# Cross-attention: rough scores over 64 rows in the two row halves of the array, with operands laid out anew

## The chip, the cores and the metric

The kernel runs on one core of a Trainium2 chip. The metric is the device time of one execution in microseconds. The kernel before takes 4041.8 us, the median of 3 runs (4040.86 to 4047.03).

## What is computed

A decoder layer on x of shape 16 x 224 x 512 with a context of 16 x 750 x 512: self-attention, cross-attention, a quantised feed-forward part. The change touches the cross-attention alone:

```python
q = (latent @ wq.T).reshape(B, S_q, H, D)       # H = 16, D = 64, S_q = 224
k = (inputs @ wk.T).reshape(B, S_kv, HK, D)     # HK = 4, S_kv = 750
v = (inputs @ wv.T).reshape(B, S_kv, HK, D)
q = rmsnorm(q, q_norm_w)
k = rmsnorm(k, k_norm_w)
...
scores = jnp.einsum('bkgqd,bksd->bkgqs', q, k)
attn = jax.nn.softmax(scores.astype(jnp.float32), axis=-1).astype(q.dtype)
out = jnp.einsum('bkgqs,bksd->bkgqd', attn, v)
```

## The kernel before

The stages follow each other: self-attention, the query projection, cross-attention, feed-forward. In cross-attention (`cross_attention`, from line 941) a batch has 8 units of two heads each, and 16 batches make 128 units. Four heads, so two units, share one key head j = u // 2.

A unit has two passes over the scores. The rough pass finds each query's maximum: for each of its two heads and two halves of 112 queries (s = 0 to 3, `rough_scores`, line 1232) TensorE multiplies the queries by all 750 keys in two products, 512 and 238 columns wide (line 1239), into the two PSUM banks of `max_bank`, and VectorE reduces the 750 columns to one negated maximum (`maximum`, line 1424). There is one `max_bank`, so the next rough product waits for the reduce. After the fourth, TensorE spreads the maxima over the columns (`spread_max`, line 1246) and VectorE copies the rounded queries into `q_max` (line 1429) and writes the shift into four rows under them (line 1431). The exact pass (`scores`, line 1249) makes the scores transposed, keys on partitions, six tiles of 125 keys by 448 queries: line 1256 multiplies `k_high` by `qs`, line 1257 adds `k_low` times `q_max`. ScalarE takes the exponent (line 1332), and TensorE weighs the values with it in plain fp32 (line 1268), which the trace shows as two records a product.

Numbers are split in a high part, rounded to fp32r, and a low part, the rest. `qs` holds a query's high part in rows 0 to 63 and its low part in rows 64 to 127; `k_high` holds a key's high part twice; `k_low` holds the low part in rows 0 to 63 and ones in the four rows below. So both rough and first exact product contract over 128 rows, and give key high times (query high + query low).

The keys' transposes come as six pieces a batch (`turn_k`), the queries' as eight (`turn_q`). ScalarE rounds them (`high_k`, line 1318, `high_q`, line 1325), VectorE takes the rests (`low_k`, line 1410, `low_q`, line 1417).

The order of the work on each engine is written out by hand: `ORDER` (line 1051) gives a unit's steps, the same for all engines, where m is a rough pass step of the next unit, s an exact score tile, w a weighing of values, n a part of the quotient, x the spread and shift, p a place for a piece of `PIECES` (projection of context, transposes, output product). Each engine walks through it and takes its own part, and semaphores tie them together.

Elsewhere, self-attention weighs its values with four products side by side in four column strips of 32 (lines 475 and 478, one strip for each head), between full products.

## Time and profile before

| | us |
|---|---|
| median of 3 runs | 4041.8 |
| profiled execution | 4043.78 |
| its span, first to last instruction | 4041.7 |
| TensorE busy | 3396.4 (84%) |
| VectorE busy | 2612.8 (65%) |
| ScalarE busy | 1969.0 (49%) |
| first rough product starts | 1288.4 |
| last rough product starts | 3041.9 |

The mean granted clock of TensorE is 0.919 of full speed. The groups of the page are summed by line; a matmul's duration in them reaches into the next one's, because matmuls are pipelined, so that in a dense stretch the distance of two starts tells what a product takes. "Idle before" names the engine and line whose semaphore came last; "issue" stands where the engine waited for nothing that the profile shows.

### The profile page before, as it was taken

What the parts mean: (1) busy time and instruction counts of PE and PEld (TensorE: products, weight loads), DVE (VectorE), ACT (ScalarE), POOL (GpSimd) and SP (SyncE); (2) the same over time, 40 slices, a digit from 0 to 9 for tenths busy, and PEclk for the clock granted to TensorE, in tenths of its full rate; (3) what the DMA queues carried; (4) which work ended last, traced back from release to release, by engine and by line L of the source; (5) the groups of instructions that cost most, each with busy time, mean ns of one, the idle gap of its engine ahead of it and who ended that gap; (6) DMA issues with size and microseconds to landing.
All of it is one profiled execution on the core that took longest, in us unless ns stands there. A gap on an engine that the chain in (4) does not pass through costs nothing. (4 is left out here: it accounts for less than half of the span.)

```text
span 4041.7 us, 55012 instructions
## 1 busy us (share of the span) xinstructions
PE 3396.4 (84%) x15392; PEld 2469.0 (61%) x15392; DVE 2612.8 (65%) x4511; ACT 1969.0 (49%) x4273; POOL 555.3 (14%) x526
## 2 busy tenths in 40 slices
PE   2788778786894999999999999999994799992399
PEld 2666666665673666666666666666652688772287
DVE  5666666664663766666666666666676665777853
ACT  2444444443453544444444455444443333776763
POOL 2222222221241110111000011011100110000000
PEclk9888888887896999999999999999996899996699
DMA  1000000000333111111111111111103445678874
GB/s 56 19 28 14 28 28 27 28 14 23 112 122 87 32 37 40 42 35 42 40 40 35 40 31 41 34 42 36 42 16 140 154 147 184 242 276 314 307 256 161
DMA packets 289056, 342.82 MB, mean 85 GB/s; under 512 B 137760, under 2 KB 162336, under 8 KB 287776
## 3 DMA queue, kind: packets, MB, share of 16 engines
q1 hardware_dynamic: 284608, 320.40, 25.1%
q0 software_dynamic: 4320, 20.97, 1.3%
q8 instruction: 49, 0.80, 0.1%
q14 instruction: 79, 0.65, 0.1%
HBM read 228.04 MB, written 113.25 MB: 84 GB/s over the span
## 5 line engine op out<-in xcount | busy, mean ns | idle before, releaser
L1268 PE MATMUL b_pv<-b_expo,b_v 125*128 125x448 f32 x1536 | 697.1, 546 | 0.0
L1424 DVE TENSOR_REDUCE b_neg_max<-b_max 112x1 fp32r<-112x750 f32 x512 | 480.3, 938 | 326.1 <-PE b_max L1239 320.1
L1332 ACT ACTIVATE b_expo<-b_score 125x448 f32<-125x448 f32 x768 | 415.1, 541 | 543.2 <-PE b_score L1257 410.6
L1256 PE MATMUL b_score<-b_qs,b_k_high 128*125 128x448 f32 x768 | 454.9, 592 | 28.1 <-DVE b_q_max L1431 27.8
L1239 PE MATMUL b_max<-b_k_high,b_qs 128*112 128x512 f32 (+1 forms) x1024 | 293.8, 368 | 14.5 <-DVE b_neg_max L1424 14.0
L1268 PEld LDWEIGHTS b_pv<-b_expo,b_v 125*128 125x128 f32 x1536 | 260.1, 192 | 64.0 <-issue 29.0
L1257 PE MATMUL b_score<-b_q_max,b_k_low 68*125 68x448 f32 x768 | 285.2, 371 | 0.0
L532 ACT ACTIVATE a_prob<-a_prob,a_neg_max 112x112 f32<-112x112 f32 (+1 forms) x512 | 215.4, 422 | 123.2 <-DVE a_neg_max L644 123.2
L67 PE MATMUL d_prod<-f_wd_high,f_d_ot_high 128*128 128x512 f32 x336 | 132.8, 395 | 139.2 <-DVE f_d_ot_low L2323 139.2
L1256 PEld LDWEIGHTS b_score<-b_qs,b_k_high 128*125 128x125 f32 x768 | 144.4, 188 | 149.4 <-issue 115.0
L1239 PEld LDWEIGHTS b_max<-b_k_high,b_qs 128*112 128x112 f32 x1024 | 168.2, 180 | 93.6 <-DVE b_neg_max L1424 47.3
L698 POOL TENSOR_TENSOR a_prob<-a_prob,a_inv_total 112x448 f32<-112x448 f32 (+1 forms) x128 | 164.6, 1307 | 421.4 <-DVE a_inv_total L649 421.4
L67 PE MATMUL b_piece<-b_wkv_high,b_cpair_high 128*125 128x512 f32 x384 | 184.1, 480 | 40.6 <-POOL b_cpair_low L1490 37.5
L541 ACT ACTIVATE a_early<-a_turn 112x448 f32<-112x448 f32 x128 | 69.5, 544 | 267.2 <-PE a_turn L461 266.7
L1257 PEld LDWEIGHTS b_score<-b_q_max,b_k_low 68*125 68x125 f32 x768 | 146.5, 191 | 86.8 <-issue 84.6
L1490 POOL TENSOR_TENSOR b_cpair_low<-b_craw,b_cpair_high 128x500 fp32r<-128x500 f32 x96 | 121.8, 1275 | 545.9 <-ACT b_cpair_high L1296 544.9
L1496 POOL TENSOR_TENSOR b_square<-b_kv 125x256 f32<-125x256 f32 x96 | 60.0, 625 | 989.9 <-ACT b_kv L1303 989.9
L1907 ACT ACTIVATE f_g_out<-g_prod 128x512 f32<-128x512 f32 x168 | 99.9, 595 | 175.5 <-PE g_prod L69 174.3
L67 PE MATMUL a_shared<-a_wqkv_high,a_xnt_high 128*112 128x512 f32 x384 | 159.1, 414 | 7.7 <-DVE a_rot_b L603 5.6
L67 PE MATMUL a_score<-a_kpad_high,a_qt_high 128*112 128x448 f32 x192 | 94.8, 494 | 81.8 <-DVE a_kpad_low L621 81.8
L1303 ACT ACTIVATE b_kv<-b_piece 125x512 f32<-125x512 f32 x96 | 57.3, 597 | 217.1 <-PE b_piece L69 217.1
L67 PEld LDWEIGHTS d_prod<-f_wd_high,f_d_ot_high 128*128 128x128 f32 x336 | 63.4, 189 | 157.1 <-DVE f_d_ot_low L2323 144.5
(296 smaller groups left out, 8580.8 us busy)
## 6 DMA issues: line engine op xcount, KB each, us to landing
b_q<-qn SPq DMA_DIRECT2D x512, 56.0 KB, 2.0
b_craw<-in_ctx_t_dram SPq DMA_DIRECT2D x96, 250.0 KB, 2.7
gate<-f_g_out SPq DMA_DIRECT2D x84, 256.0 KB, 2.0
f_g_in<-gate SPq DMA_DIRECT2D x42, 512.0 KB, 4.0
up<-f_g_out SPq DMA_DIRECT2D x84, 256.0 KB, 2.3
f_o_u<-up SPq DMA_DIRECT2D x42, 512.0 KB, 9.1
f_d_p<-gated SPq DMA_DIRECT2D x72, 256.0 KB, 4.3
f_d_u<-up SPq DMA_DIRECT2D x72, 256.0 KB, 4.7
```

Source lines behind the costliest of these rows:

```text
L67: pe.matmul(out, sh, mh, start=start, stop=False)
L532: act.activation(prob[g][:, h, c], prob[g][:, h, c], ACT.Exp, bias=neg_max[:, q, h:h + 1], scale=SCALE, accum_out=total[:, q, h:h + 1]).th ...
L541: act.activation(early[:, 2 * n:2 * n + 2, :], bank[0:TQ, 0:2 * SEQ].rearrange("p (h k) -> p h k", h=2), ACT.Copy).then_inc(early_done, 1)
L698: pool.tensor_tensor(pr[:, :, c0:c1], pr[:, :, c0:c1], inv_total[:, q, :, None].broadcast_to([TQ, GH, c1 - c0]), ALU.mult).then_inc(prob_d ...
L1239: m = pe.matmul(max_bank[0:TQ, c0:c1], qs[:, h, q * TQ:(q + 1) * TQ], k_high[:, j, c0:c1], start=True, stop=True)
L1256: pe.matmul(bank, k_high[:, j, cols], qs[:, 2 * u:2 * u + 2, :].rearrange("p h t -> p (h t)"), start=True, stop=False)
L1257: pe.matmul(bank, k_low[:, j, cols], q_max[u % 2][:, :, :].rearrange("p h t -> p (h t)"), start=False, stop=True).then_inc(score_done, 1)
L1268: pe.matmul(pv_bank[u % 2][:, 0:2 * SEQ], v[:, t, j // 2, pair_, :].rearrange("p a d -> p (a d)"), expo[place(u, t)][:, :], start=t == 0, ...
L1332: act.activation(expo[place(u, t)][:, :], score_bank[t % 2][0:CW, 0:2 * SEQ], ACT.Exp).then_inc(exp_done, 1)
L1424: dve.tensor_reduce(neg_max[:, s:s + 1], max_bank[0:TQ, 0:CTX], AX.X, ALU.max, negate=True).then_inc(max_done, 1)
L1490: pool.tensor_tensor(cpair[n % 2][1][:, :, :], craw[n % 2][:, :, :], bits(cpair[n % 2][0][:, :, :]), ALU.subtract).then_inc(c_low, 1)
L1907: act.activation(out[n % 4][:, :], prod_bank[n % 4][:, :], ACT.Copy).then_inc(copied, 1)
```

## The change

The operands are laid out so that each row half of the array holds something complete:

| tile | rows 0 to 63 | rows 64 to 127 |
|---|---|---|
| `q_twice` (was `qs`) | query high | query high |
| `q_max` | shift in rows 0 to 3, else 0 | query low |
| `k_split` (was `k_high`) | key high | key low |
| `k_max` (new; was `k_low` in part) | ones in rows 0 to 3, else 0 | key high |

A rough step is now two products of 376 columns (`ROUGH`), each over 64 rows: rows 0 to 63 with keys 0 to 375 and rows 64 to 127 with keys 374 to 749, into two banks. They give key high times query high, without the query's low part. The reduce reads the two blocks of 376. The exact scores are `k_split` times `q_twice` and `k_max` times `q_max`, both over 128 rows, with the same sum as before. The rounding of a key piece becomes two activations of 64 rows each, and the copy of the queries into `q_max` goes, with its wait; `q_max` now has place for all heads. In the built program the two rough products lie at row positions 0 and 64 of 64-row tiles, and every other product of the stage is where it was.

```diff
--- before.py
+++ after.py
@@ -935,7 +935,7 @@
 CW = 125
 CT = CTX // CW
 KVW = KVH * XD
-KROWS = XD + 4
+ROUGH = 376
 
 
 def cross_attention(nc, ident, ctx_t, qn, x1, wkv_t, wo_t, norm_w, x2, NB=BATCH):
@@ -979,12 +979,12 @@
         square = sb("square", [CW, KVH, XD])
         mean_sq = sb("mean_sq", [CW, CT * KVH])
         k_root, newton = sb("k_root", [CW, CT * KVH]), sb("newton", [CW, CT * KVH])
-        k_high = sb("k_high", [P, KVH, CTX], F32R)
-        k_low = sb("k_low", [KROWS, KVH, CTX], F32R)
+        k_split = sb("k_split", [P, KVH, CTX], F32R)
+        k_max = sb("k_max", [P, KVH, CTX], F32R)
         v = sb("v", [CW, CT, 2, 3, XD])
         q2 = [sb(f"q2_{i}", [TQ, NQ, 2, 2, XD]) for i in range(4)]
-        qs = sb("qs", [P, XH, SEQ], F32R)
-        q_max = [sb(f"q_max{i}", [KROWS, 2, SEQ], F32R) for i in range(2)]
+        q_twice = sb("q_twice", [P, XH, SEQ], F32R)
+        q_max = sb("q_max", [P, XH, SEQ], F32R)
         neg_max = sb("neg_max", [TQ, 4], F32R)
         eye4 = sb("eye4", [TQ, 4, TQ], F32R)
         own_tile = sb("own_tile", [4, 4, TQ])
@@ -1235,8 +1235,10 @@
                 pe.wait_ge(qt_low, at(b, 8, u + 1))
                 pe.wait_ge(kt_high, at(b, 6, 3 * (j // 2) + 3))
                 wait(pe, max_done, at(b, 32, 4 * u + s))
-                for c0, c1 in ((0, 512), (512, CTX)):
-                    m = pe.matmul(max_bank[0:TQ, c0:c1], qs[:, h, q * TQ:(q + 1) * TQ], k_high[:, j, c0:c1], start=True, stop=True)
+                for i, keys in enumerate((k_split, k_max)):
+                    r = slice(i * XD, (i + 1) * XD)
+                    m = pe.matmul(max_bank[0:TQ, 512 * i:512 * i + ROUGH], q_twice[r, h, q * TQ:(q + 1) * TQ],
+                                  keys[r, j, i * (CTX - ROUGH):i * (CTX - ROUGH) + ROUGH], start=True, stop=True)
                 m.then_inc(rough_done, 1)
 
             def spread_max(b, u, _):
@@ -1253,9 +1255,10 @@
                 pe.wait_ge(kt_low, at(b, 6, 3 * (j // 2) + 3))
                 wait(pe, exp_done, at(b, 48, 6 * u + t - 1))
                 bank = score_bank[t % 2][0:CW, 0:2 * SEQ]
-                pe.matmul(bank, k_high[:, j, cols], qs[:, 2 * u:2 * u + 2, :].rearrange("p h t -> p (h t)"), start=True, stop=False)
-                pe.matmul(bank, k_low[:, j, cols], q_max[u % 2][:, :, :].rearrange("p h t -> p (h t)"), start=False,
-                          stop=True).then_inc(score_done, 1)
+                for i, (keys, queries) in enumerate(((k_split, q_twice), (k_max, q_max))):
+                    m = pe.matmul(bank, keys[:, j, cols], queries[:, 2 * u:2 * u + 2, :].rearrange("p h t -> p (h t)"),
+                                  start=i == 0, stop=i == 1)
+                m.then_inc(score_done, 1)
 
             def weigh_values(b, u, t):
 
@@ -1315,14 +1318,17 @@
                 act.wait_ge(kt_done, at(b, 6, n + 1))
                 if n % 3 == 0:
                     wait(act, score_done, at(b - 1, 48, 24 * half + 24))
-                act.activation(k_high[:, 2 * half:2 * half + 2, 2 * c * CW:2 * (c + 1) * CW],
-                               piece_bank[BANK[("kt", n)]][:, 0:4 * CW].rearrange("p (j t) -> p j t", j=2), ACT.Copy,
-                               scale=k_weight[:, 0:1]).then_inc(kt_high, 1)
+                for i, keys in enumerate((k_split, k_max)):
+                    r = slice(i * XD, (i + 1) * XD)
+                    m = act.activation(keys[r, 2 * half:2 * half + 2, 2 * c * CW:2 * (c + 1) * CW],
+                                       piece_bank[BANK[("kt", n)]][r, 0:4 * CW].rearrange("p (j t) -> p j t", j=2), ACT.Copy,
+                                       scale=k_weight[r, 0:1])
+                m.then_inc(kt_high, 1)
 
             def high_q(b, n):
                 act.wait_ge(qt_done, at(b, 8, n + 1))
                 wait(act, score_done, at(b - 1, 48, 6 * n + 6))
-                act.activation(qs[:, 2 * n:2 * n + 2, :], piece_bank[BANK[("qt", n)]][:, 0:2 * SEQ].rearrange("p (h t) -> p h t", h=2),
+                act.activation(q_twice[:, 2 * n:2 * n + 2, :], piece_bank[BANK[("qt", n)]][:, 0:2 * SEQ].rearrange("p (h t) -> p h t", h=2),
                                ACT.Copy).then_inc(qt_high, 1)
 
             def exponent(b, u, t):
@@ -1405,30 +1411,29 @@
             def low_k(b, n):
                 half, c = n // 3, n % 3
                 dve.wait_ge(kt_high, at(b, 6, n + 1))
-                sel = (slice(0, XD), slice(2 * half, 2 * half + 2), slice(2 * c * CW, 2 * (c + 1) * CW))
+                sel = (slice(XD, P), slice(2 * half, 2 * half + 2), slice(2 * c * CW, 2 * (c + 1) * CW))
                 bank = piece_bank[BANK[("kt", n)]]
-                dve.scalar_tensor_tensor(k_low[sel], bank[0:XD, 0:4 * CW].rearrange("p (j t) -> p j t", j=2),
-                                         k_weight[0:XD, 0:1], bits(k_high[sel]), ALU.mult, ALU.subtract).then_inc(kt_low, 1)
+                dve.scalar_tensor_tensor(k_split[sel], bank[XD:P, 0:4 * CW].rearrange("p (j t) -> p j t", j=2),
+                                         k_weight[XD:P, 0:1], bits(k_max[sel]), ALU.mult, ALU.subtract).then_inc(kt_low, 1)
 
             def low_q(b, n):
 
                 dve.wait_ge(qt_high, at(b, 8, n + 1))
-                low = qs[XD:P, 2 * n:2 * n + 2, :]
-                dve.tensor_tensor(low, piece_bank[BANK[("qt", n)]][XD:P, 0:2 * SEQ].rearrange("p (h t) -> p h t", h=2), bits(low),
-                                  ALU.subtract).then_inc(qt_low, 1)
+                sel = (slice(XD, P), slice(2 * n, 2 * n + 2))
+                dve.tensor_tensor(q_max[sel], piece_bank[BANK[("qt", n)]][XD:P, 0:2 * SEQ].rearrange("p (h t) -> p h t", h=2),
+                                  bits(q_twice[sel]), ALU.subtract).then_inc(qt_low, 1)
 
             def maximum(b, u, s):
                 dve.wait_ge(rough_done, at(b, 32, 4 * u + s + 1))
                 if s == 0:
                     wait(dve, spread_done, at(b, U, u))
-                dve.tensor_reduce(neg_max[:, s:s + 1], max_bank[0:TQ, 0:CTX], AX.X, ALU.max, negate=True).then_inc(max_done, 1)
+                dve.tensor_reduce(neg_max[:, s:s + 1], max_bank[0:TQ, :].rearrange("p (i c) -> p i c", i=2)[:, :, 0:ROUGH],
+                                  AX.XY, ALU.max, negate=True).then_inc(max_done, 1)
 
             def shift(b, u, _):
 
-                wait(dve, score_done, at(b, 48, 6 * (u - 1)))
-                dve.tensor_copy(q_max[u % 2][0:XD, :, :], bits(qs[0:XD, 2 * u:2 * u + 2, :]))
                 dve.wait_ge(spread_done, at(b, U, u + 1))
-                dve.tensor_tensor(q_max[u % 2][XD:KROWS, :, :].rearrange("p h t -> p (h t)"),
+                dve.tensor_tensor(q_max[0:4, 2 * u:2 * u + 2, :].rearrange("p h t -> p (h t)"),
                                   piece_bank[BANK[("x", u)]][0:4, 0:2 * SEQ], own_tile[:, :, :].rearrange("p s t -> p (s t)"),
                                   ALU.mult).then_inc(shift_done, 1)
 
@@ -1465,7 +1470,9 @@
             def constants():
 
                 dve.memset(v[:, :, :, 1, :], 1.0)
-                dve.memset(bits(k_low[XD:KROWS, :, :]), 1.0)
+                dve.memset(bits(q_max[0:XD, :, :]), 0.0)
+                own.done(dve.memset(bits(k_max[0:XD, :, :]), 0.0))
+                dve.memset(bits(k_max[0:4, :, :]), 1.0)
                 dve.tensor_copy(eye4[:, :, :], ident[0:TQ, None, 0:TQ].broadcast_to([TQ, 4, TQ]))
                 dve.tensor_copy(own_tile[:, :, :], ident[0:4, 0:4, None].broadcast_to([4, 4, TQ]))
                 dve.wait_ge(w_in, 64)
```

TensorE, in a unit of the batch loop, two steps m, each after an exact tile (lines 1256 and 1257, after the change both 1259) and before a weighing of values (line 1268, after 1271). Before:

```order
L1256 MATMUL b_score<-b_qs,b_k_high 125x448
L1257 MATMUL b_score<-b_q_max,b_k_low 125x448
L1239 MATMUL b_max<-b_k_high,b_qs 112x512
L1239 MATMUL b_max<-b_k_high,b_qs 112x238
L1268 MATMUL b_pv<-b_expo,b_v 128x448
L1256 MATMUL b_score<-b_qs,b_k_high 125x448
L1257 MATMUL b_score<-b_q_max,b_k_low 125x448
L1239 MATMUL b_max<-b_k_high,b_qs 112x512
```

After:

```order
L1259 MATMUL b_score<-b_q_twice,b_k_split 125x448
L1259 MATMUL b_score<-b_q_max,b_k_max 125x448
L1240 MATMUL b_max<-b_k_split,b_q_twice 112x376
L1240 MATMUL b_max<-b_k_max,b_q_twice 112x376
L1271 MATMUL b_pv<-b_expo,b_v 128x448
L1259 MATMUL b_score<-b_q_twice,b_k_split 125x448
L1259 MATMUL b_score<-b_q_max,b_k_max 125x448
L1240 MATMUL b_max<-b_k_split,b_q_twice 112x376
```

The pair of rough products stands at the same place, 376 and 376 columns wide instead of 512 and 238, between full products on both sides.

VectorE, in the first batch, from the last of the rough reduces of a unit (line 1424, after 1430) over the quotient to the shift. Before:

```order
L1424 TENSOR_REDUCE b_neg_max<-b_max 112x1 x2
L1441 TENSOR_TENSOR b_excess<-b_pv,b_recip 64x448
L1442 SCALAR_TENSOR_TENSOR b_excess<-b_excess,b_recip 64x448
L1444 SCALAR_TENSOR_TENSOR b_attn<-b_excess,b_pv 64x448
L1410 SCALAR_TENSOR_TENSOR b_k_low<-b_piece,b_k_weight,b_k_high 64x2x250
L1429 CAST b_q_max<-b_qs 64x448
L1431 TENSOR_TENSOR b_q_max<-b_piece,b_own_tile 4x448
L1449 TENSOR_TENSOR b_attnt_low<-b_attn,b_attnt_high 64x448
```

After:

```order
L1430 TENSOR_REDUCE b_neg_max<-b_max 112x1 x2
L1446 TENSOR_TENSOR b_excess<-b_pv,b_recip 64x448
L1447 SCALAR_TENSOR_TENSOR b_excess<-b_excess,b_recip 64x448
L1449 SCALAR_TENSOR_TENSOR b_attn<-b_excess,b_pv 64x448
L1416 SCALAR_TENSOR_TENSOR b_k_split<-b_piece,b_k_weight,b_k_max 64x2x250
L1436 TENSOR_TENSOR b_q_max<-b_piece,b_own_tile 4x448
L1454 TENSOR_TENSOR b_attnt_low<-b_attn,b_attnt_high 64x448
```

The CAST between the key piece's rest and the shift is gone, and the rest of the order stands.

ScalarE, in the first batch's first unit, the rounding of key pieces (line 1318, after 1323) between exponents. Before:

```order
L1332 ACTIVATE b_expo<-b_score 125x448
L1318 ACTIVATE b_k_high<-b_piece,b_k_weight 128x2x250
L1332 ACTIVATE b_expo<-b_score 125x448
L1318 ACTIVATE b_k_high<-b_piece,b_k_weight 128x2x250
L1332 ACTIVATE b_expo<-b_score 125x448 x4
L1318 ACTIVATE b_k_high<-b_piece,b_k_weight 128x2x250
```

After:

```order
L1338 ACTIVATE b_expo<-b_score 125x448
L1323 ACTIVATE b_k_split<-b_piece,b_k_weight 64x2x250
L1323 ACTIVATE b_k_max<-b_piece,b_k_weight 64x2x250
L1338 ACTIVATE b_expo<-b_score 125x448
L1323 ACTIVATE b_k_split<-b_piece,b_k_weight 64x2x250
L1323 ACTIVATE b_k_max<-b_piece,b_k_weight 64x2x250
L1338 ACTIVATE b_expo<-b_score 125x448 x4
L1323 ACTIVATE b_k_split<-b_piece,b_k_weight 64x2x250
L1323 ACTIVATE b_k_max<-b_piece,b_k_weight 64x2x250
```

Each rounding is now two activations in a row, and the exponents behind it stand one instruction later.

## Rows read from the trace of the kernel before

**Rows 1.** Windows: stretch, us; PE, weight loads, DVE, ACT, POOL busy; clock; DMA share, GB/s.
```profile
1500.00:3000.00 1500.00, 1439.72 (x5903) 966.24 (x5903) 998.61 (x1498) 734.99 (x1364) 146.87 (x156) 0.99 0.15 38
```

**Rows 2.** Timeline of TensorE: start, duration, engine, line, operation, tiles, shape, count, idle before.
```profile
2021.36 0.51 PE L1239 MATMUL b_max<-b_k_high,b_qs 128*112 128x512 f32 x2
2021.70 0.92 PE L1268 MATMUL b_pv<-b_expo,b_v 125*128 125x448 f32 x2
...
2022.89 0.60 PE L1239 MATMUL b_max<-b_k_high,b_qs 128*112 128x512 f32 x2
```

**Rows 3.** Timeline of all engines: a rough pair, its reduce, the next pair.
```profile
2011.26 0.51 PE L1239 MATMUL b_max<-b_k_high,b_qs 128*112 128x512 f32 x2
...
2011.80 0.94 DVE L1424 TENSOR_REDUCE b_neg_max<-b_max 112x1 fp32r<-112x750 f32 x1 [0.30 <-PE b_max L1239]
...
2012.80 0.27 PEld L1239 LDWEIGHTS b_max<-b_k_high,b_qs 128*112 128x112 f32 x2 [0.25 <-DVE b_neg_max L1424]
...
2013.22 0.92 PE L1268 MATMUL b_pv<-b_expo,b_v 125*128 125x448 f32 x2
```

**Rows 4.** Timeline of TensorE, then of its weight loads, around self-attention's column strips.
```profile
389.32 0.39 PE L68 MATMUL a_shared<-a_wqkv_high,a_xnt_low 128*112 128x512 f32 x1
389.55 0.39 PE L69 MATMUL a_shared<-a_wqkv_low,a_xnt_high 128*112 128x512 f32 x1
389.87 0.59 PE L475 MATMUL a_shared<-a_early,a_v 112*32 112x224 f32 x8
390.27 0.38 PE L478 MATMUL a_shared<-a_late,a_v 112*32 112x112 f32 x8
390.58 0.60 PE L426 MATMUL a_shared<-ident,a_qk 112*128 112x112 f32 x4
...
389.32 0.17 PEld L69 LDWEIGHTS a_shared<-a_wqkv_low,a_xnt_high 128*112 128x112 f32 x1
389.87 0.16 PEld L475 LDWEIGHTS a_shared<-a_early,a_v 112*32 112x32 f32 x8 [0.37 <-issue]
...
390.58 0.39 PEld L426 LDWEIGHTS a_shared<-ident,a_qk 112*128 112x128 f32 x4 [0.17 <-issue]
```

**Rows 5.** The same place, records that start within 0.04 us.
```profile
389.87 0.40 PE L475 MATMUL a_shared<-a_early,a_v 112*32 112x224 f32 x4
```

**Rows 6.** Timeline of TensorE around line 1246.
```profile
2028.97 0.37 PE L1257 MATMUL b_score<-b_q_max,b_k_low 68*125 68x448 f32 x1
2029.18 0.37 PE L1246 MATMUL b_piece<-b_eye,b_neg_max 112*4 112x448 f32 x1
2029.39 0.37 PE L1256 MATMUL b_score<-b_qs,b_k_high 128*125 128x448 f32 x1
```

**Rows 7.** Timeline of all engines: a late shift and the product behind it.
```profile
2045.06 0.38 DVE L1429 CAST b_q_max<-b_qs 64x448 fp32r<-64x448 f32 x1
2045.45 0.62 DVE L1431 TENSOR_TENSOR b_q_max<-b_piece,b_own_tile 4x448 fp32r<-4x448 f32 x1
...
2046.20 0.46 PE L1256 MATMUL b_score<-b_qs,b_k_high 128*125 128x448 f32 x1 [1.08 <-DVE b_q_max L1431]
```

**Rows 8.** Waits, 1400 to 3000: who waits for whom, total us, times, longest.
```profile
PE b_score L1256 <- DVE b_q_max L1431: 24.2, 29, 1.1
```

**Rows 9.** Groups by line, VectorE, then ScalarE: count, busy us, mean ns, idle before.
```profile
L1429 DVE CAST b_q_max<-b_qs 64x448 fp32r<-64x448 f32 x114 | 43.4, 381 | 1.8
...
L1325 ACT ACTIVATE b_qs<-b_piece 128x448 fp32r<-128x448 f32 x128 | 69.2, 541 | 30.0 <-PE b_piece L1220 30.0
L1340 ACT ACTIVATE b_recip<-b_pv 64x448 f32<-64x448 f32 x128 | 68.9, 538 | 75.1 <-PE b_pv L1268 75.1
L1318 ACT ACTIVATE b_k_high<-b_piece,b_k_weight 128x500 fp32r<-128x500 f32 x96 | 65.0, 677 | 44.8 <-PE b_piece L1209 43.5
```

**Rows 10.** Timeline of VectorE at the start of cross-attention.
```profile
1239.42 2.56 DVE L1468 MEMSET b_k_low<- 4x3000 f32 x1 [0.66 <-issue]
...
1252.08 0.42 DVE L1387 TENSOR_REDUCE b_mean_sq<-b_square 125x4 f32<-125x256 f32 x1 [9.34 <-POOL b_square L1496]
```


## The prediction

> **What bounds the kernel now.** I read the table of windows first. In the 1500 us from 1500 to 3000, all of them cross-attention, TensorE is busy for 1439.7 us at a granted clock of 0.99, VectorE for 999, ScalarE for 735 and DMA for 15% [rows 1]. So in this stage time is what TensorE's queue takes, plus the 60 us in which it stands idle. The changed step, line 1239, stands four times in each of 128 units: 512 pairs of products.
>
> Records of one matmul overlap the next, so a product's price is the distance between starts. In the timeline a rough pair starts at 2021.36 and the next product at 2021.70: 0.34 us for 750 columns [rows 2]. Products of 512 columns start 0.23 apart [rows 4], so the 238-column half takes 0.11. Products of 448 columns take 0.21, in the rows around line 1246 [rows 6].
>
> Behind that lies a second loop that is nearly as long. The rough pair of 2011.26 is read by a VectorE reduce from 2011.80, which lasts 0.94, and the weight load of the next pair starts at 2012.80, released by it: 1.54 us from pair to pair [rows 3]. Where TensorE isn't kept waiting, the same pieces take 2022.89 - 2021.36 = 1.53 [rows 2]. Both loops must shorten for a gain.
>
> **The change, part by part.**
>
> 1. The rough pair. Instead of 512 + 238 columns over 128 rows there are two products of 376 columns over 64 rows each, in the two row halves of the array. Between 0.11 for 238 and 0.23 for 512 columns, 376 columns take 0.11 + 138/274 x 0.12 = 0.17. What the pair costs hangs on three questions: do the halves run together, what does it cost to enter such a split, and what does it cost to leave it.
>
> The trace has no row-split product. The nearest rows are the column-split ones of self-attention, where four products lie in four column strips [rows 4]. They do run together: four records of line 475 start inside a window of 0.04 us [rows 5], and eight records (four products of 224 columns, two records each) are over in 0.40 us. So I take 0.01 for the second half's start. If the halves ran one after the other, the pair would take 0.17 + 0.17 = 0.34, as now.
>
> Entering: ahead of the split group, line 69's product takes 389.55 to 389.87 = 0.32 instead of 0.23, so +0.09, and the group's first weight load starts only at 389.87, though the loader had been free since 389.49; its idle time is put down to issue and not to any engine [rows 4]. Within a stage the load normally starts with the product ahead of it, as at 389.32 [rows 4]. The load itself is then no longer hidden: at 2012.80, where a rough pair had to wait for VectorE and so also loads late, it takes 2013.22 - 2012.80 = 0.42 instead of 0.34, so +0.08 [rows 3].
>
> Leaving: line 478 has half the columns of line 475 and should take 0.20, but the next group starts 0.31 later, so +0.11, of which I put 0.01 down to four strips where here there are two. Again the next load starts late, with idle time put down to issue [rows 4]. That next load is no longer hidden either; its nearest row is again the late load of 2012.80, +0.08.
>
> Sum of a pair with these prices: 0.09 + 0.08 + 0.17 + 0.01 + 0.10 + 0.08 = 0.53, against 0.34: **+0.19 us, x 512 = +97 us** of TensorE's time. With one of the two loads still hidden it is 0.45, +56. If a row split costs nothing to enter and leave, the pair takes 0.18 and the sum is -0.16 x 512 = -82 us. These are the two ends. I take the upper sum, since the only split rows of this trace pay it at each of the group's two sides, with nothing to wait for. It isn't certain: a column split and a row split are different switches. One row speaks for cheap switches: line 1246, a product with only 4 stationary columns that asks for a 32-column strip, starts 0.21 after its forerunner and is followed 0.21 later, with no surcharge [rows 6]. But it is a single fp32r product in no company, and its record in the built program addresses all column strips, so it is weak evidence.
>
> The Trainium skill, "TensorEngine Tiling (Array Packing)", section Tiling Modes, says "Changing tiling mode (not just tile) drains the TensorE". By that rule, the trace agrees for column strips (the +0.09 and +0.11 above), and the change, which alternates between full and split products 512 times, would pay at every pair.
>
> 2. What of +97 lies on the path. TensorE's idle 60 us per 1500 [rows 1] is 71 us over the stage's 1765. It is mostly VectorE arriving late. A slower TensorE gives VectorE time, and a pair that waits for VectorE has its switch inside the wait. I let half, 35 us, be absorbed.
>
> 3. VectorE's copy at line 1429 goes: 0.381 us [rows 9], x 128 = 49 us of VectorE. It counts only where TensorE waits for the shift behind it, as at 2045.06: copy, then shift from 2045.45, then the score product at 2046.20, 1.08 us late [rows 7]. The table of waits has 29 such waits in the 1600 us from 1400 to 3000 [rows 8], so 32 in the stage: 32 x 0.38 = -12 us. The reduce now reads two blocks of 376 instead of 750 in a row. A grouped reduce of 256 elements takes 0.42 [rows 10] and the one of 750 takes 0.94: 1.05 ns an element between them, so groups add nothing visible and 752 elements cost what 750 did.
>
> 4. ScalarE's k_high is now two copies of 64 partitions, each of the same 500 columns. An activation over 64 partitions costs what one over 128 costs (0.54 for 64x448 on line 1340, against 0.54 for 128x448 on line 1325), so 96 more at 0.677: +65 us on ScalarE [rows 9]. It is busy for half the stage [rows 1], and an exponent is needed three products after it is made. I take 0 on the path inside the loop and +2 us in the opening, where three such pairs stand in a row with nothing else to do (3 x 0.68). If the cover is gone it costs up to 65.
>
> 5. Two clearing memsets at the start: one of 4x3000 took 2.56 us, so 3584 and 3000 more columns are +5.6 us on VectorE, before an idle stretch of 9.34 us [rows 10]: nothing.
>
> 6. The second score product contracts over 128 rows instead of 68. Both forms have 448 columns and start 0.21 apart [rows 6]: nothing.
>
> Sum: +97 - 35 - 12 + 2 = **+52 us** on the profiled execution's 4043.8, 4096, and as the median of the runs is 2.0 below it, **4094 us** (+1.3%). The case's own range is 4053 (one load hidden, same relief: 56 - 45 = +11) to 4129 (nothing absorbed: 97 - 10 = +87).
>
> **The rivals.**
>
> A. The split costs nothing to enter or leave and the halves overlap. The pair takes 0.18. TensorE gains 82 us. The loop through VectorE shortens too: the reduce would start some 0.16 earlier, so 1.54 - 0.16 = 1.38, about TensorE's own 1.53 - 0.16 = 1.37; it may hold back 15 us. -82 + 15 - 12 + 2 = -77: **3965 us**. This is the case on the other side; it decides at a switch price of 0.16 us per pair, below which the pair itself gains. For it: the four strips do overlap [rows 5] and line 1246. Against it: the late loads at both ends of the split group [rows 4]. The Trainium skill, "TensorE: Matmul & The Clock Gate", Part 3, has products in distinct row groups start about 4 ns apart, so that two halves cost about one; with that alone the sum would be this rival's. No run here shows it for rows.
>
> B. The switch is paid and the two halves' weight loads come one after the other, +0.08 per pair: +41, **4135 us**. Against it: the first loads of line 475's strips all start inside the window of 0.04 us, not one load apart [rows 5].
>
> C. No switch price, but the second half starts one load late: 0.26 instead of 0.34, -41 - 12 + 2 + 5 = -46: **3996 us**.
>
> D. The change doesn't do what it says: the halves run one after the other at no extra cost. Then only the copy is gone: -12 + 2, **4032 us**.
>
> **How the numbers follow.** Forecast 0.45, A 0.28, B 0.12, C 0.07, D 0.08. About 0.2% is what a measurement of this kernel can tell from no change (8 us: 4034 to 4050). Slower by more: forecast and B, less 0.03 for more relief than I allow: 0.54. Within: these 0.03 and half of D, which stands at the 0.2% line: 0.07. Faster: A, C and the other half of D: 0.39. The two signs are both likely, and the range has to reach from A to B: 3960 to 4140; the likeliest case alone has 4053 to 4129.
>
> **What would show it.** In the profile after, the distance from a split pair's first start to the next product's: 0.18 for A, 0.26 for C, 0.34 for D; and for the forecast 0.45 to 0.53, counted with the extra on the product ahead and behind, with weight loads of line 1240 and of the product after it starting late and their idle time put down to issue. The two halves' starts should be about 0.01 apart, against 0.08 in B and 0.17 in D. VectorE should have 49 us less and ScalarE 65 us more, with TensorE waiting for ScalarE's k copies hardly ever. The forecast is wrong if the loads of the halves start during the product ahead, as those of full products do, or if VectorE's lateness swallows far more than 35 us.

## The result, and the profile after

| | before | after |
|---|---|---|
| median of the runs, us | 4043.51 | 4087.64 |
| lowest to highest | 4040.86 to 4047.03 | 4084.86 to 4091.97 |
| runs | 4 | 4 |
| profiled execution (span) | 4043.78 (4041.7) | 4086.59 (4084.9) |
| first rough product starts | 1288.4 | 1286.8 |
| last rough product starts | 3041.9 | 3083.9 |
| TensorE, VectorE, ScalarE busy | 3396.4, 2612.8, 1969.0 | 3445.6, 2574.7, 2035.2 |

The change makes the kernel slower by 1.1%: the ratio is 1.011, with a 95% interval of 1.0092 to 1.0127. From the first rough product to the last it takes 1797.1 us instead of 1753.5, and these 43.6 us are the whole difference of the two spans (43.2).

The rough products and what follows, after the change, in the timeline of TensorE (start, duration, engine, line, operation, out<-in, stationary and moving shapes, number of products in the record); it answers to [rows 2]:

```profile
2001.87 0.71 PE L1259 MATMUL b_score<-b_q_twice,b_k_split 128*125 128x448 f32 x1
2002.42 0.37 PE L1259 MATMUL b_score<-b_q_max,b_k_max 128*125 128x448 f32 x1
2002.72 0.42 PE L1240 MATMUL b_max<-b_k_split,b_q_twice 64*112 64x376 f32 x1
2002.72 0.42 PE L1240 MATMUL b_max<-b_k_max,b_q_twice 64*112 64x376 f32 x1
2003.07 1.02 PE L1271 MATMUL b_pv<-b_expo,b_v 125*128 125x448 f32 x2
2003.58 0.71 PE L1259 MATMUL b_score<-b_q_twice,b_k_split 128*125 128x448 f32 x1
```

The two halves start together. But the product ahead of them, of 448 columns, takes 2002.72 - 2002.42 = 0.30 instead of the 0.21 that it takes in a dense stretch [rows 6], and the pair takes 2003.07 - 2002.72 = 0.35, although 376 columns alone are worth 0.17. The weight loads show why, in the timeline of the weight loader (the same columns; in brackets how long the loader was idle before, and what ended that):

```profile
2002.22 0.19 PEld L1259 LDWEIGHTS b_score<-b_q_max,b_k_max 128*125 128x125 f32 x1 [0.19 <-issue]
2002.72 0.17 PEld L1240 LDWEIGHTS b_max<-b_k_split,b_q_twice 64*112 64x112 f32 x1 [0.31 <-DVE b_neg_max L1430]
2002.72 0.17 PEld L1240 LDWEIGHTS b_max<-b_k_max,b_q_twice 64*112 64x112 f32 x1
2003.07 0.30 PEld L1271 LDWEIGHTS b_pv<-b_expo,b_v 125*128 125x128 f32 x2 [0.18 <-issue]
```

Between products of the same kind a load starts while the product ahead still runs, as at 2002.22 under the product of 2001.87. The loads of line 1240 start only with their own products, at 2002.72, the two at the same time. The bracket names the reduce, but that was over 0.30 us earlier, at 2001.48 + 0.94 = 2002.42, as its row in the timeline of VectorE shows:

```profile
2001.48 0.94 DVE L1430 TENSOR_REDUCE b_neg_max<-b_max 112x1 fp32r<-112x752 f32 x1 [0.83 <-PE b_max L1240]
```

So the reduce doesn't account for the last 0.30 us. Late in the same way is the load of line 1271 behind the pair, after 0.18 us in which nothing that the profile shows held it. These are the late loads of [rows 4], now around rows instead of columns.

Over 1400 to 3000 I took the median distance from each kind of product to the next. Before a pair it is 0.298 instead of 0.207 us (line 1259) and 0.317 instead of 0.232 (line 69): +0.09. From the pair to the next product it is 0.350, and the halves start 3 ns apart. The product behind a pair takes 0.480 instead of 0.379 (two of line 1271) or 0.306 instead of 0.209 (line 1259): +0.10. The sum is 0.09 + 0.35 + 0.10 = 0.54 against 0.34 before, +0.20 us a pair, and 512 pairs make +102 us. Where a group of four transposes follows (lines 1209 and 1220, 70 of 446 pairs) the surcharge behind is only 0.055, so that the mean over all pairs is +0.19 us, +99 us in all.

The table of windows (length, then busy time and instruction count of TensorE, weight loader, VectorE, ScalarE and GpSimd, granted clock, DMA share, GB/s) answers to [rows 1]:

```profile
1500.00:3000.00 1500.00, 1448.41 (x5762) 873.47 (x5762) 942.21 (x1364) 775.60 (x1418) 143.89 (x156) 0.99 0.15 37
```

The granted clock is 0.99 as before, so the clock is no rival explanation. TensorE is idle for 52 us where it was idle for 60. Of the page's groups (busy, mean ns | idle before) four matter: the reduce has not become cheaper (941 ns, 938 before), and the loads of line 1240 wait mostly for nothing named.

```profile
L1430 DVE TENSOR_REDUCE b_neg_max<-b_max 112x1 fp32r<-112x752 f32 x512 | 481.8, 941 | 335.9 <-PE b_max L1240 329.0
L1240 PE MATMUL b_max<-b_k_split,b_q_twice 64*112 64x376 f32 x512 | 218.6, 427 | 24.0 <-DVE b_neg_max L1430 23.8
L1240 PE MATMUL b_max<-b_k_max,b_q_twice 64*112 64x376 f32 x512 | 218.6, 427 | 0.0
L1240 PEld LDWEIGHTS b_max<-b_k_split,b_q_twice 64*112 64x112 f32 x512 | 88.1, 172 | 200.5 <-issue 122.7
```

The table of waits from 1400 to 3000 (who waited for whom: us, times, longest) has the row that answers to [rows 8], the last of these and now smaller, and three that have grown. Before, they were 12.2 us in 61 waits (the rough product's load, for nothing named), 47.3 us in 143 (the same load, for the reduce) and 15.4 us in 47 (VectorE, for ScalarE's rounded keys).

```profile
PEld b_max L1240 <- issue: 92.4, 251, 0.7
PEld b_max L1240 <- DVE b_neg_max L1430: 72.5, 167, 0.8
DVE b_k_split L1416 <- ACT b_k_max L1323: 50.7, 70, 1.5
PE b_score L1259 <- DVE b_q_max L1436: 9.3, 14, 0.7
```

In the opening the six activations of line 1323 stand in three pairs:

```profile
1273.45 0.67 ACT L1323 ACTIVATE b_k_split<-b_piece,b_k_weight 64x500 fp32r<-64x500 f32 x1 [5.65 <-PE b_piece L1209]
1274.13 0.67 ACT L1323 ACTIVATE b_k_max<-b_piece,b_k_weight 64x500 fp32r<-64x500 f32 x1
```

Each takes 0.67 us for half the partitions, where one over 128 took 0.677 [rows 9].

### The profile page after: what moved, and what is told of

It reads as the page before. It is cut to its first block and busy times, and to the rows that moved or that the text cites. A ratio compares the mean times of both kernels' runs of the same rounds, so it can differ in the third digit from the quotient of the medians.

```text
span 4084.9 us, 54870 instructions
## 1 busy us (share of the span) xinstructions
PE 3445.6 (84%) x15392; PEld 2383.3 (58%) x15392; DVE 2574.7 (63%) x4385; ACT 2035.2 (50%) x4369; POOL 552.0 (14%) x526
## 5 line engine op out<-in xcount | busy, mean ns | idle before, releaser
L1271 PE MATMUL b_pv<-b_expo,b_v 125*128 125x448 f32 x1536 | 726.8, 565 | 0.0
L1430 DVE TENSOR_REDUCE b_neg_max<-b_max 112x1 fp32r<-112x752 f32 x512 | 481.8, 941 | 335.9 <-PE b_max L1240 329.0
L1259 PE MATMUL b_score<-b_q_twice,b_k_split 128*125 128x448 f32 x768 | 459.2, 598 | 11.0 <-DVE b_q_max L1436 10.0
L1259 PE MATMUL b_score<-b_q_max,b_k_max 128*125 128x448 f32 x768 | 284.0, 370 | 0.0
L1240 PE MATMUL b_max<-b_k_split,b_q_twice 64*112 64x376 f32 x512 | 218.6, 427 | 24.0 <-DVE b_neg_max L1430 23.8
L1259 PEld LDWEIGHTS b_score<-b_q_twice,b_k_split 128*125 128x125 f32 x768 | 145.1, 189 | 136.9 <-issue 96.7
L1240 PE MATMUL b_max<-b_k_max,b_q_twice 64*112 64x376 f32 x512 | 218.6, 427 | 0.0
L1240 PEld LDWEIGHTS b_max<-b_k_split,b_q_twice 64*112 64x112 f32 x512 | 88.1, 172 | 200.5 <-issue 122.7
L1259 PEld LDWEIGHTS b_score<-b_q_max,b_k_max 128*125 128x125 f32 x768 | 146.7, 191 | 86.4 <-issue 84.0
```

What stands on the lines that cost most here:

```text
L1240: m = pe.matmul(max_bank[0:TQ, 512 * i:512 * i + ROUGH], q_twice[r, h, q * TQ:(q + 1) * TQ], keys[r, j, i * (CTX - ROUGH):i * (CTX - ROUGH ...
L1259: m = pe.matmul(bank, keys[:, j, cols], queries[:, 2 * u:2 * u + 2, :].rearrange("p h t -> p (h t)"), start=i == 0, stop=i == 1)
L1271: pe.matmul(pv_bank[u % 2][:, 0:2 * SEQ], v[:, t, j // 2, pair_, :].rearrange("p a d -> p (a d)"), expo[place(u, t)][:, :], start=t == 0, ...
L1430: dve.tensor_reduce(neg_max[:, s:s + 1], max_bank[0:TQ, :].rearrange("p (i c) -> p i c", i=2)[:, :, 0:ROUGH], AX.XY, ALU.max, negate=True) ...
```

## The experiments

My theory is that the pair pays for a change between full and row-split products, on the way in and on the way out, and gains by the overlap of its halves. The rival explanation is that the pair costs nothing much, and that the rest of the change does it: the new layout, with its second activation per key piece and the wait order behind it. A second rival is that the halves don't really overlap. The eight kernels were timed in three groups, each beside runs of the kernel before on the same chip. "Over before" is the difference of medians within the group. "Stage" is the distance from the first to the last rough product in the profiled run. "Waits" is my count over 1400 to 3000 of how far the distances between TensorE's products exceed the short ones of their kind (the tenth percentile). Its level depends on what is taken as the short distance, so its differences are what counts.

| kernel | median | over before | ratio, 95% | stage | waits |
|---|---|---|---|---|---|
| before | | 0 | | 1753.5 | 157 |
| after | 4087.64 | +44.1 | 1.0092 to 1.0127 | 1797.1 | 109 |
| full rough products (`e1_full_rough`) | 4050.83 | +6.0 | 1.0006 to 1.0024 | 1756.6 | 163 |
| both halves in one row half (`e2_one_half`) | 4165.73 | +120.9 | 1.028 to 1.0312 | 1873.8 | 97 |
| one of two products split (`e3_one_switched`) | 4162.82 | +118.0 | 1.0276 to 1.0307 | 1870.4 | 95 |
| pair made twice (`e4_pair_twice`) | 4153.24 | +108.4 | 1.0253 to 1.0284 | 1864.2 | 89 |
| full, with the copy back (`e5_full_with_copy`) | 4060.67 | +17.3 | 1.0022 to 1.0049 | 1766.4 | not counted |
| full, earlier signal (`e6_early_signal`) | 4025.24 | -18.1 | 0.9939 to 0.9966 | 1734.4 | 144 |
| before, second activation (`e7_before_second_copy`) | 4057.78 | +14.5 | 1.002 to 1.0044 | 1765.3 | 169 |
| split, earlier signal (`e8_split_early_signal`) | 4057.89 | +11.2 | 1.0017 to 1.004 | 1765.6 | 85 |

### The layout without the row split

The layout of after is kept, but both rough products contract over all 128 rows, 376 columns each. They read the keys' low part too and so wait for it, but no row of the table of waits has a rough product waiting for `k_split`.

```diff
-                pe.wait_ge(kt_high, at(b, 6, 3 * (j // 2) + 3))
+                pe.wait_ge(kt_low, at(b, 6, 3 * (j // 2) + 3))
...
-                for i, keys in enumerate((k_split, k_max)):
-                    r = slice(i * XD, (i + 1) * XD)
-                    m = pe.matmul(max_bank[0:TQ, 512 * i:512 * i + ROUGH], q_twice[r, h, q * TQ:(q + 1) * TQ],
-                                  keys[r, j, i * (CTX - ROUGH):i * (CTX - ROUGH) + ROUGH], start=True, stop=True)
+                for i in range(2):
+                    m = pe.matmul(max_bank[0:TQ, 512 * i:512 * i + ROUGH], q_twice[:, h, q * TQ:(q + 1) * TQ],
+                                  k_split[:, j, i * (CTX - ROUGH):i * (CTX - ROUGH) + ROUGH], start=True, stop=True)
```

> The new layout with its rough step undone in one respect: the two products of 376 columns contract over all 128 rows (k_split with q_twice, so key high and key low times query high), so no product of the stage is split. It waits for the keys' low part. Theory 'switch' (going into and out of 64-row products costs about 0.2 us a pair beyond what the overlap gives): pair back at 0.34 us start to start, the product ahead at 0.21 and the one behind without surcharge; with VectorE's copy gone 4031 us, 4022 to 4044, so at or a little under the kernel before. Rival 'layout' (the doubled key activations and the new tiles cost the time): it stays above 4070. Rival 'relief' (what was absorbed in waits comes back at once): 4040 to 4050.

Measured: 4050.83, +6.0 over before. Timeline of TensorE:

```profile
2200.35 0.40 PE L69 MATMUL b_piece<-b_wo_low,b_attnt_high 128*112 128x512 f32 x1
2200.58 0.50 PE L1239 MATMUL b_max<-b_k_split,b_q_twice 128*112 128x376 f32 x2
2200.92 0.37 PE L1258 MATMUL b_score<-b_q_twice,b_k_split 128*125 128x448 f32 x1
2201.12 0.37 PE L1258 MATMUL b_score<-b_q_max,b_k_max 128*125 128x448 f32 x1
```

The product ahead takes 0.23, the pair 0.34, the product behind 0.20: all surcharges are gone, and with them 38 of the 44 us (44.1 - 6.0). So the row split is what costs. But the layout alone, which I had at a gain, is a small loss, and the time lies above the 4022 to 4044 that I expected of this run. The rival 'relief' (4040 to 4050) came nearer: as the surcharges went, TensorE's waits rose from 109 to 163 us. In the table of waits the rough loads wait for nothing named as little as before the change (12.7 us, where after has 92.4), but their waits for the reduce and VectorE's waits for ScalarE are as large as in after:

```profile
PEld b_max L1239 <- issue: 12.7, 60, 0.7
PEld b_max L1239 <- DVE b_neg_max L1429: 72.5, 166, 1.0
DVE b_k_split L1415 <- ACT b_k_max L1322: 51.0, 73, 1.3
PE b_score L1258 <- DVE b_q_max L1435: 13.1, 29, 0.7
```

### The overlap taken away

Both products of a pair use rows 0 to 63, so they can't run together; the switch in and out stays.

```diff
-                for i, keys in enumerate((k_split, k_max)):
-                    r = slice(i * XD, (i + 1) * XD)
+                for i in range(2):
+                    r = slice(0, XD)
...
-                                  keys[r, j, i * (CTX - ROUGH):i * (CTX - ROUGH) + ROUGH], start=True, stop=True)
+                                  k_split[r, j, i * (CTX - ROUGH):i * (CTX - ROUGH) + ROUGH], start=True, stop=True)
```

> The changed kernel, but both 376-column products use rows 0 to 63 (the same row half, the same mode, nothing side by side; the rough scores are the same numbers). Theory 'switch with overlap': the switches cost what they did and the overlap is lost: the second half starts 0.17 later instead of 0.00, the pair takes 0.52 instead of 0.35, 512 x 0.17 = 87 us more, of which some 25 are absorbed: about 4150 us. Rival 'the halves do not really overlap, the records only start together': no change from 4087.

Measured: 4165.73, and 120.9 - 44.1 = +77 us over after. Timeline of TensorE:

```profile
2199.74 0.37 PE L1259 MATMUL b_score<-b_q_max,b_k_max 128*125 128x448 f32 x1
2200.04 0.60 PE L1240 MATMUL b_max<-b_k_split,b_q_twice 64*112 64x376 f32 x2
2200.57 1.02 PE L1271 MATMUL b_pv<-b_expo,b_v 125*128 125x448 f32 x2
```

The pair takes 0.53 instead of 0.35. That is one product of 376 columns more, 0.17 x 512 = 87 us, of which 77 reach the end (I had expected 62). The overlap in after is real, and this is its worth. The rival that the halves don't overlap is out. Two median distances split what the switch costs inside the pair: 0.263 from the first half to the second and 0.260 to the next product. Each is 0.17 plus 0.09, first for the late load, then for the way out.

### One switched product

Of the full rough pair, the second product alone is put on rows 0 to 63.

```diff
-                for i in range(2):
-                    m = pe.matmul(max_bank[0:TQ, 512 * i:512 * i + ROUGH], q_twice[:, h, q * TQ:(q + 1) * TQ],
-                                  k_split[:, j, i * (CTX - ROUGH):i * (CTX - ROUGH) + ROUGH], start=True, stop=True)
+                for i, r in enumerate((slice(0, P), slice(0, XD))):
+                    m = pe.matmul(max_bank[0:TQ, 512 * i:512 * i + ROUGH], q_twice[r, h, q * TQ:(q + 1) * TQ],
+                                  k_split[r, j, i * (CTX - ROUGH):i * (CTX - ROUGH) + ROUGH], start=True, stop=True)
```

> The full rough step of e1_full_rough, but its second product contracts over rows 0 to 63 alone (this leaves the keys' low part out of half of the rough scores). One 64-row product between two full ones, nothing side by side: the switch price by itself. Theory 'switch': the first product takes 0.17 + 0.09, the second 0.35 to the next start, the next one 0.10 more than usual: 0.71 with all surcharges against 0.34 in e1, 512 x 0.37 = 189 us, less 50 to 60 absorbed: e1 plus about 130, 4150 to 4170. Rival 'it is the use of two row halves at once that costs (two banks, two loads), not the change of mode': near e1, under 4060.

Measured: 4162.82, 112 us over the kernel with two full products, which was timed beside it and differs from it in nothing but these 64 rows. In the timeline the two rough products stand in one record:

```profile
2203.08 0.40 PE L69 MATMUL b_piece<-b_wkv_low,b_cpair_high 128*125 128x512 f32 x1
2203.31 0.69 PE L1239 MATMUL b_max<-b_k_split,b_q_twice 128*112 128x376 f32 x2
2203.93 0.47 PE L1258 MATMUL b_score<-b_q_twice,b_k_split 128*125 128x448 f32 x1
2204.24 0.37 PE L1258 MATMUL b_score<-b_q_max,b_k_max 128*125 128x448 f32 x1
```

Line 69 takes its plain 0.23 here, since a full product follows it. The pair takes 0.62 instead of 0.34 and the product behind it 0.31 instead of 0.20. So one excursion into the split costs 0.28 + 0.11 = 0.39 by these rows, 0.37 by the medians (0.09 in, 0.18 in the split product's own slot, 0.10 behind). That is 0.37 x 512 = 190 us of TensorE. The stage grew by 114, as 68 us of waits went (163 x 1756.6 / 1600 = 179 against 95 x 1870.4 / 1600 = 111): 190 - 68 = 122, which closes to 8 (some 4 of them are the smaller surcharge ahead of transposes). The switch is shown without any overlap and without two row halves.

### The pair made twice

```diff
-                for i, keys in enumerate((k_split, k_max)):
+                for i, keys in 2 * ((0, k_split), (1, k_max)):
```

> The changed kernel with each rough pair made twice in a row (same result, written again). The second pair needs no switch. Theory 'switch': it costs only its columns, 0.17 to 0.18 us, as its loads are hidden: pair start to pair start 0.17, +90 us, some 25 absorbed: about 4150 us. Rival 'every 64-row pair drains the array, whatever stands ahead': 0.35 us more per pair, +180, less 40: above 4210.

Measured: 4153.24, 108.4 - 44.1 = +64 us over after. Timeline of TensorE:

```profile
2204.67 0.40 PE L69 MATMUL b_piece<-b_wkv_low,b_cpair_high 128*125 128x512 f32 x1
2205.00 0.42 PE L1240 MATMUL b_max<-b_k_split,b_q_twice 64*112 64x376 f32 x1
2205.00 0.42 PE L1240 MATMUL b_max<-b_k_max,b_q_twice 64*112 64x376 f32 x1
2205.26 0.33 PE L1240 MATMUL b_max<-b_k_split,b_q_twice 64*112 64x376 f32 x1
2205.26 0.33 PE L1240 MATMUL b_max<-b_k_max,b_q_twice 64*112 64x376 f32 x1
2205.53 0.47 PE L1259 MATMUL b_score<-b_q_twice,b_k_split 128*125 128x448 f32 x1
2205.83 0.37 PE L1259 MATMUL b_score<-b_q_max,b_k_max 128*125 128x448 f32 x1
```

Ahead of the group 0.33, behind it 0.30, as around one pair. From the first pair's start to the next full product it is 0.53 instead of 0.35, so the second pair costs 0.18 by these rows (0.17 by the medians) and no switch: the price is paid per change between full and split, not per split product. A split pair of 2 x 376 columns inside a run of its own kind takes 0.17 where the full pair takes 0.34.

### The copy brought back

To the kernel with full rough products VectorE's copy of a unit's queries is added again, into a tile that nobody reads. The wait that stood ahead of it before is not: the copy of line 1429 had 1.8 us of idle time before all its 114 instances and no releaser [rows 9], so that wait held next to nothing.

```diff
+        spare = sb("spare", [XD, 2, SEQ], F32R)
...
+                dve.tensor_copy(spare[0:XD, :, :], bits(q_twice[0:XD, 2 * u:2 * u + 2, :]))
```

> e1_full_rough with VectorE's copy of 64 by 448 put back ahead of the shift, into a tile that nobody reads. Theory 'the copy was worth what the prediction said, and ScalarE's second copy of the keys took it back': 12 us more than e1's 4050.8, about 4063, and within 5 us of e7_before_second_copy, which has the same work in the old layout. Rival 'the copy never lay on the path': within 3 us of e1.

Measured: 4060.67. Over the kernel without the copy that is 17.3 - 6.0 = +11.3 us (+9.8 as the difference of the two medians, +9.8 in the stage); my term was 12. In the table of waits its mechanism is one row, 13.1 us without the copy:

```profile
PE b_score L1259 <- DVE b_q_max L1437: 23.2, 29, 1.0
```

### The second activation alone, in the kernel before

ScalarE rounds each key piece a second time, into a tile that nobody reads; all else is the kernel before.

```diff
+        spare = sb("spare", [XD, KVH, CTX], F32R)
...
+                act.activation(spare[:, 2 * half:2 * half + 2, 2 * c * CW:2 * (c + 1) * CW], piece_bank[BANK[("kt", n)]][0:XD, 0:4 * CW].rearrange("p (j t) -> p j t", j=2), ACT.Copy,
+                               scale=k_weight[0:XD, 0:1])
```

> The kernel before, with a second activation of 64 by 500 per key piece (into a tile that nobody reads) ahead of its own: ScalarE's addition by itself. Theory 'second copy on the path through VectorE': 96 times 0.68 us of ScalarE, of which some 18 us reach the end: about 4062. Prediction as it stood (0 on the path): 4044 to 4047.

Measured: 4057.78, +14.5 us (11.8 in the stage), on an engine that is busy for half the time. The table of waits shows how it gets there:

```profile
PEld b_max L1240 <- DVE b_neg_max L1427: 59.7, 156, 1.0
DVE b_k_low L1413 <- ACT b_k_high L1321: 48.7, 73, 1.1
```

VectorE's wait for the rounded keys goes from 15.4 us to 48.7, as in after. In VectorE's order the next maximum's reduce stands behind that wait. And TensorE's next rough product waits for the reduce: 47.3 us become 59.7. The second activation (+14.5) and the missing copy (-11.3) make +3.2; the layout measured +6.0. The other 2.8 us belong to the rest of the layout and weren't taken apart.

### Signal at the first of the two activations

From here on the edits follow from the findings. The kernel is again the one with full rough products. ScalarE makes first the copy that VectorE needs (rows 64 to 127, `k_max`) and signals it at once, and the other with a semaphore of its own, on which only TensorE waits. The instructions are the same.

```diff
+        kt_both = sem("kt_both")
...
+                    if held[bank][0] is kt_low:
+                        pe.wait_ge(kt_both, held[bank][1])
...
+                pe.wait_ge(kt_both, at(b, 6, 3 * (j // 2) + 3))
...
-                for i, keys in enumerate((k_split, k_max)):
+                for i, keys in ((1, k_max), (0, k_split)):
...
-                m.then_inc(kt_high, 1)
+                    m.then_inc(kt_high if i else kt_both, 1)
```

> e1_full_rough, but ScalarE rounds the keys into k_max first and signals VectorE then; the second rounding, into k_split, has a semaphore of its own that TensorE waits for. The same instructions. Theory 'ScalarE's second activation holds up VectorE (it waits 51 us for line 1322 in 1600 us, against 15 before), VectorE comes late to its reduces, and TensorE waits': VectorE's wait falls back to about 15 and 8 to 18 us come off e1's 4050.8: 4033 to 4043, level with or a little under the kernel before. Rival 'ScalarE's length itself, late exponents': within 3 us of e1.

Measured: 4025.24 with full rough products, ratio 0.9952 (0.9939 to 0.9966): 0.48% faster than before, the fastest kernel of this study, and 8 us below the range that I expected. The table of waits:

```profile
PEld b_max L1243 <- DVE b_neg_max L1434: 53.3, 162, 1.0
PE b_score L1263 <- DVE b_q_max L1440: 12.8, 28, 0.7
DVE b_k_split L1420 <- ACT b_k_max L1327: 12.3, 21, 0.7
```

VectorE's wait is below that of before, the wait for the reduce nearly down to it. The gain over the kernel without the signal is 6.0 + 18.1 = 24.1 us, where the second activation was worth 14.5: about 10 us more than I can account for. Against before, the missing copy explains 11 of the 18 us. TensorE's waits in the stage fell from 179 to 144 x 1734.4 / 1600 = 156, by 23, and the stage by 22.2, so what went is waiting. The table of waits shows where the 10 us lie: the second activation brought the loads' wait for the reduce from 47.3 to 59.7 in the old layout, but it stands at 72.5 in the new one (69.6 with the copy back, so the missing copy isn't the reason), and the earlier signal brings it to 53.3. Why the same activation makes TensorE wait more in the new layout was not tried.

The same edit in after, with the row split kept:

> The changed kernel (rough pair in the two row halves) with e6's order of the two key activations and its own semaphore. Theory: the ScalarE part is a cost of its own beside the switches. If they add up, it is 25 us under the changed kernel's 4087.6, as e6 is under e1: 4062. If VectorE's lateness is already covered by the slower TensorE (its waits fell from 157 to 109 us in 1600), less comes off: 4066 to 4080. In either case it stays slower than the kernel before, since the pair still costs 0.54 us with its surcharges against 0.34.

Measured: 4057.89, 44.1 - 11.2 = 33 us below after, more than either case expected, and still 0.29% slower than before. Against the kernel with full products and the same signal it is 11.2 + 18.1 = +29 us. The waits:

```profile
PEld b_max L1244 <- issue: 91.6, 255, 0.7
PEld b_max L1244 <- DVE b_neg_max L1435: 58.1, 168, 0.7
DVE b_k_split L1421 <- ACT b_k_max L1328: 12.1, 30, 0.8
```

The late loads at nobody's account are as in after (91.6 to 92.4): the signal repairs the layout, not the switch. Row split and layout add up, nearly: the split costs 38 us without the signal and 29 with it.

## Why the prediction came out as it did

The sum gave 4094; 4087.64 was measured, inside the forecast's own 4053 to 4129. Point by point:

- **Entering and leaving the split (0.53 against 0.34, +97).** Right in mechanism and in size: 0.54, +102 (+99 with the smaller surcharge ahead of transposes). The parts are 0.09 ahead, 0.09 for the late first load, 0.09 on the way out and 0.10 for the late load behind; the sum had 0.09, 0.08, 0.10, 0.08. The column strips of self-attention [rows 4] were a good stand-in for row halves. The Trainium skill, "TensorEngine Tiling (Array Packing)", section Tiling Modes, says that a change of the tiling mode drains TensorE; the trace agrees as far as each change costs time, 0.09 on the way in for rows as for columns.
- **The overlap (second half 0.01 later).** Right: 3 ns, and the halves' loads start together. Rivals B, C and D fall with that: the pair neither loads twice in a row nor runs one half after the other, and the kernel with both halves in one row half shows what that would be. The Trainium skill, "TensorE: Matmul & The Clock Gate", Part 3, has products in distinct row groups start about 4 ns apart; the trace agrees, with 3 ns. That settled half of rival A only: the halves are free, the switch isn't.
- **Line 1246 as evidence for cheap switches.** Rightly set aside. It costs no surcharge [rows 6] where every split product does. Why it costs none (its record addresses all column strips, which would explain it) no run tested.
- **Absorption (-35).** This term failed in size. TensorE's waits fell from 157 x 1753.5 / 1600 = 172 us to 109 x 1797.1 / 1600 = 122: -50 instead of -35. By the experiment that holds the layout fixed they fell from 179 to 122, -57: the split costs +99 there, less 57 is +42, and 38 were measured. Counted the same way, the four pairs of kernels that differ by the switch lose 57 to 68 us of waits. I had allowed for half of the idle time of [rows 1], 71 us; but a record of 0.37 us stands for a product that takes 0.21, so a short wait hides under the record of the product ahead and leaves no idle time in that table. The waits counted from distances, 172 us, were the pool to take it from.
- **The copy (-12).** Right: 9.8 to 11.3.
- **ScalarE's second activation (0 in the loop, +2 in the opening).** This step failed: +14.5. I had argued from ScalarE's own consumer on TensorE, the exponent, which has slack. The one who waits is VectorE, for the rounding itself, and behind its wait stand the reduces of the second loop, which the prediction itself had found to be nearly as long as TensorE's. The prediction looked for "TensorE waiting for ScalarE's k copies", which indeed hardly happened, and missed the way over VectorE. The six activations of the opening don't show: the first rough product came 1.6 us earlier than before.
- **Memsets, the second score product over 128 rows, the reduce: 0.** Nothing here speaks against it. The reduce takes 941 ns (938 before), line 1259 follows itself at the same distance. ScalarE has 66.2 us more (65 expected) and VectorE 38.1 less (49 less the memsets' 5.6 expected).

So two terms missed with opposite signs: the layout, at -10, is +6 measured, 16 us too low, and the row split, at 97 - 35 = +62, is +38 measured, 24 us too high. Together they are -8: +44 measured instead of +52. The sum came out closer than its terms did, and that is luck. Two sums close only to 5 and 8 us (99 - 50 against 43.6 in the stage, and the one-switched kernel), and the 10 us of the earlier signal stay open.

## What to carry to other kernels

A short row-split step between full products pays about 0.37 us per excursion here (0.09 in, 0.18 at its own load and exit, 0.10 at the next load), and the column strips of self-attention show the like on their way in and out (0.09 and 0.11) [rows 4]; a split pair saves 0.17, so by these distances three pairs in a row are the fewest that pay (3 x 0.17 against 0.37), which was not run. When a producer gets a second instruction, follow the engine that waits in order for it, not the slack of the engine's own last consumer, and signal at the first of the two: here that order alone was worth 24 us. Idle time in a table of busy shares is no upper bound on what a slower step can absorb; count the waits from the distances of starts.

## What the runs showed of the hardware

- A product over rows 0 to 63 alone, with no partner in the other half, pays the whole switch price: one excursion cost 0.37 us, and 512 of them made the kernel 112 us slower.
- Within a run of split products nothing is paid again: the doubled pair starts 0.26 after the first (0.17 and the first's late load) and the full product 0.26 after the second (0.17 and the way out), so that the second pair adds just its 0.17.
- An activation over 64 partitions and 500 columns takes 0.67 us, as one over 128. A copy cut in two by partitions so costs twice, +66 us of ScalarE here.
